# Inner triples spread over the other tiles, and a third buffer for the block diagonal, in a two-layer interaction network

### What is the reference?

```python
def _cin_layer(x_prev, x0, W, b):
    return jnp.einsum('bik,bjk,hij->bhk', x_prev, x0, W) + b[None, :, None]
x1 = _cin_layer(inputs, inputs, W1, b1)      # W1: 128 x 26 x 26
x2 = _cin_layer(x1, inputs, W2, b2)          # W2: 128 x 128 x 26
res = jnp.concatenate([x1, x2], axis=1)
return jnp.sum(res, axis=-1)                 # 512 x 256
```

### What does the change do?

Each tile of the high half gets 2 more rows, each of the low half 8, all of them inner triples, so that the 26 tiles are 128 rows deep; 507 inner rows are left, in 4 tiles. For this `move_high` and `move_low` each issue a second DMA, the inner moves go from 17 to 16 in each chunk, and GpSimd folds the inner coefficients in two parts, the fill first. The batches of tiles become 12, the last ones (26, 29) and (29, 30), and the tiles from 26 on, in place of those from 28 on, use the three-matmul form with a bank of their own. `x_diag` has three buffers in place of two, and the load of a block's diagonal waits for the block three before it.

```diff
-LOW_K, HIGH_K = LOW_MOVED + AA, HIGH_MOVED + BB
-
-INNER = 5
+LOW_PLACE, HIGH_PLACE = LOW_MOVED + AA, HIGH_MOVED + BB
+INNER = 4
 AABB = AA + BB
+FIRST, LAST = 128 - LOW_PLACE, 128 - HIGH_PLACE
+REST = AABB - FIRST - LAST
+A_FILL, A_REST = cut(A_PIECES, 0, FIRST), cut(A_PIECES, FIRST, AA)
+B_REST, B_FILL = cut(B_PIECES, 0, BB - LAST), cut(B_PIECES, BB - LAST, BB)
...
-INNER_ROWS = AABB * HALF
-ROWS = [HIGH_K] * HALF + [LOW_K] * HALF + [128] * (INNER - 1) + [INNER_ROWS - 128 * (INNER - 1)]
+INNER_ROWS = REST * HALF
+ROWS = [128] * S_INNER + [128] * (INNER - 1) + [INNER_ROWS - 128 * (INNER - 1)]
...
-           (26, 28), (28, 30), (30, 31)]
+           (26, 29), (29, 30)]
 SLOTS_OF_PRODS = 3
-APART = 11
+DIAGS = 3
+APART = 10
...
-        x_diag = [sb(f"x_diag{slot}", [128, TB, GB, MC]) for slot in range(2)]
+        x_diag = [sb(f"x_diag{slot}", [128, TB, GB, MC]) for slot in range(DIAGS)]
...
         def move_high(queue, c):
-            queue.dma_start(moments[c][HIGH_MOVED:HIGH_K, MC:MC + HALF, :],
+            queue.dma_start(moments[c][HIGH_MOVED:HIGH_PLACE, MC:MC + HALF, :],
                             moments[c][AA:AA + BB, 0:HALF, :]).then_inc(moved_high[c], 16)
+            queue.dma_start(moments[c][HIGH_PLACE:, MC:MC + HALF, :],
+                            moments[c][1 + AABB - LAST:1 + AABB, MC + HALF:MC + M, :]).then_inc(moved_high[c], 16)
 
         def move_low(queue, c):
-            queue.dma_start(moments[c][LOW_MOVED:LOW_K, HALF:M, :],
+            queue.dma_start(moments[c][LOW_MOVED:LOW_PLACE, HALF:M, :],
                             moments[c][0:AA, 0:HALF, :]).then_inc(moved_low[c], 16)
+            queue.dma_start(moments[c][LOW_PLACE:, HALF:M, :],
+                            moments[c][1:1 + FIRST, MC + HALF:MC + M, :]).then_inc(moved_low[c], 16)
...
             for t in range(2, BLOCKS):
-                sp.wait_ge(filled, BLOCK_FILL[t - 2] + FILLS)
+                sp.wait_ge(filled, BLOCK_FILL[max(t - DIAGS, 0)] + FILLS)
                 load_diag(sp, t, 0, GB, diag_loaded[t])
...
+            fold(nc.gpsimd, FILL_AA, H, A_FILL, HALF, high_y, 1, NB, high_aa)
+            fold(nc.gpsimd, FILL_BB, H, B_FILL, HALF + NA, high_y, NB, 1, high_bb).then_inc(fill_folded, 1)
...
             pe.wait_ge(placed, PLACED)
+            pe.wait_ge(fill_ready, 1)
             pe.wait_ge(sums_ready, 1)
...
                 if u0 == 0:
-                    act.wait_ge(moved_high[c], 16)
+                    act.wait_ge(moved_high[c], 32)
                 if u0 == S_LOW:
-                    act.wait_ge(moved_low[c], 16)
+                    act.wait_ge(moved_low[c], 32)
```

More of the change, by code:

```diff
@@ L46, with cut @@
 B_PIECES = [(0, 6, 0, 0), (6, 5, 0, 1), (11, 1, 5, 0), (12, 4, 0, 2), (16, 2, 4, 0), (18, 3, 0, 3)]
+def cut(pieces, row0, row1):
+    out = []
+    for row, n, p, q in pieces:
+        a, b = max(row, row0), min(row + n, row1)
+        if a < b:
+            out.append((a, b - a, p + a - row, q + a - row))
+    return out
 LOW_MOVED, HIGH_MOVED = LOW_ROWS, HIGH_ROWS
-LOW_K, HIGH_K = LOW_MOVED + AA, HIGH_MOVED + BB
-INNER = 5
+LOW_PLACE, HIGH_PLACE = LOW_MOVED + AA, HIGH_MOVED + BB
+INNER = 4
 AABB = AA + BB
+FIRST, LAST = 128 - LOW_PLACE, 128 - HIGH_PLACE
+REST = AABB - FIRST - LAST
+A_FILL, A_REST = cut(A_PIECES, 0, FIRST), cut(A_PIECES, FIRST, AA)
+B_REST, B_FILL = cut(B_PIECES, 0, BB - LAST), cut(B_PIECES, BB - LAST, BB)
 S_LOW, S_INNER = HALF, 2 * HALF
 SLOTS = S_INNER + INNER
-INNER_ROWS = AABB * HALF
-ROWS = [HIGH_K] * HALF + [LOW_K] * HALF + [128] * (INNER - 1) + [INNER_ROWS - 128 * (INNER - 1)]
+INNER_ROWS = REST * HALF
+ROWS = [128] * S_INNER + [128] * (INNER - 1) + [INNER_ROWS - 128 * (INNER - 1)]
 CHUNK = BATCH // 2
@@ L187, in build @@
         placed = sem("placed")
+        fill_folded = sem("fill_folded")
+        fill_ready = sem("fill_ready")
         inner_folded = sem("inner_folded")
@@ L264, in build @@
         high_bb = d[:, HALF:HALF + NA, high_at + 1 + AA:high_at + 1 + AABB]
-        INNER_AA, INNER_BB = S_INNER * H + NA * AABB, S_INNER * H + AA
+        INNER_AA, INNER_BB = S_INNER * H + NA * REST - FIRST, S_INNER * H + AA - FIRST
+        FILL_AA, FILL_BB = (S_LOW + NA) * H + LOW_PLACE, HIGH_PLACE - (BB - LAST)
         def move_high(queue, c):
-            queue.dma_start(moments[c][HIGH_MOVED:HIGH_K, MC:MC + HALF, :],
+            queue.dma_start(moments[c][HIGH_MOVED:HIGH_PLACE, MC:MC + HALF, :],
                             moments[c][AA:AA + BB, 0:HALF, :]).then_inc(moved_high[c], 16)
+            queue.dma_start(moments[c][HIGH_PLACE:, MC:MC + HALF, :],
+                            moments[c][1 + AABB - LAST:1 + AABB, MC + HALF:MC + M, :]).then_inc(moved_high[c], 16)
         def move_low(queue, c):
-            queue.dma_start(moments[c][LOW_MOVED:LOW_K, HALF:M, :],
+            queue.dma_start(moments[c][LOW_MOVED:LOW_PLACE, HALF:M, :],
                             moments[c][0:AA, 0:HALF, :]).then_inc(moved_low[c], 16)
+            queue.dma_start(moments[c][LOW_PLACE:, HALF:M, :],
+                            moments[c][1:1 + FIRST, MC + HALF:MC + M, :]).then_inc(moved_low[c], 16)
         INNER_MOVES = []
         for third in range(HALF):
-            at, end = AABB * third, AABB * (third + 1)
+            at, end = REST * third, REST * (third + 1)
             while at < end:
                 stop = min(end, (at // 128 + 1) * 128)
-                INNER_MOVES.append((third, at - AABB * third, at, stop - at))
+                INNER_MOVES.append((third, FIRST + at - REST * third, at, stop - at))
                 at = stop
@@ L304, in load_diag @@
                 rows = slice(K * bl, K * (bl + 1))
-                queue.dma_start(x_diag[t % 2][rows, bl % TB, g0:g1, :].rearrange("p g m -> p (g m)"),
+                queue.dma_start(x_diag[t % DIAGS][rows, bl % TB, g0:g1, :].rearrange("p g m -> p (g m)"),
                                 x_cols[rows, (t * GB + g0) * MC:(t * GB + g1) * MC]).then_inc(loaded, 16)
@@ L330, in _ @@
             sp.dma_start(b2_raw[:, :], b2).then_inc(small_loaded, 16)
+            sp.wait_ge(diag_zeroed, 3)
             for t in range(2, BLOCKS):
-                sp.wait_ge(filled, BLOCK_FILL[t - 2] + FILLS)
+                sp.wait_ge(filled, BLOCK_FILL[max(t - DIAGS, 0)] + FILLS)
                 load_diag(sp, t, 0, GB, diag_loaded[t])
@@ L352, in _ @@
             nc.gpsimd.memset(x_diag[1][:, :, :, :], 0.0).then_inc(diag_zeroed, 1)
+            nc.gpsimd.memset(x_diag[2][:, :, :, :], 0.0).then_inc(diag_zeroed, 1)
             pool.wait_ge(w2_lo_ready, len(W2_PARTS))
@@ L357, in _ @@
             nc.gpsimd.memset(s[:, 0:S_LOW, ALONE:HIGH_MOVED], 0.0).then_inc(placed, 1)
-            nc.gpsimd.memset(s[:, 0:S_LOW, HIGH_K:], 0.0).then_inc(placed, 1)
-            nc.gpsimd.memset(s[:, S_LOW:S_INNER, LOW_K:], 0.0).then_inc(placed, 1)
             nc.gpsimd.memset(s[:, SLOTS - 1, ROWS[-1]:], 0.0).then_inc(placed, 1)
             pool.wait_ge(kept, C_FILL + HALF)
-            nc.gpsimd.tensor_copy(s[:, S_LOW:S_LOW + NA, LOW_MOVED:LOW_K], d[:, 0:NA, 0:AA]).then_inc(placed, 1)
-            nc.gpsimd.tensor_copy(s[:, NA:HALF, HIGH_MOVED:HIGH_K], d[:, NA:HALF, AA:AB_AT]).then_inc(placed, 1)
+            nc.gpsimd.tensor_copy(s[:, S_LOW:S_LOW + NA, LOW_MOVED:LOW_PLACE], d[:, 0:NA, 0:AA]).then_inc(placed, 1)
+            nc.gpsimd.tensor_copy(s[:, NA:HALF, HIGH_MOVED:HIGH_PLACE], d[:, NA:HALF, AA:AB_AT]).then_inc(placed, 1)
             nc.gpsimd.tensor_copy(s[:, 0:HALF, 0:1], d[:, 0:HALF, high_at:high_at + 1]).then_inc(placed, 1)
@@ L367, in _ @@
                                   ).then_inc(placed, 1)
[L368 to L375, removed]
+            pairs_at = high_at + 1
+            nc.gpsimd.tensor_copy(s[:, S_LOW:S_LOW + NA, LOW_PLACE:], d[:, HALF:HALF + NA, pairs_at:pairs_at + FIRST]
+                                  ).then_inc(placed, 1)
+            nc.gpsimd.tensor_copy(s[:, NA:HALF, HIGH_PLACE:], d[:, HALF + NA:M, pairs_at + AABB - LAST:pairs_at + AABB]
+                                  ).then_inc(placed, 1)
+            fold(nc.gpsimd, FILL_AA, H, A_FILL, HALF, high_y, 1, NB, high_aa)
+            fold(nc.gpsimd, FILL_BB, H, B_FILL, HALF + NA, high_y, NB, 1, high_bb).then_inc(fill_folded, 1)
+            nc.gpsimd.tensor_copy(sums(S_INNER * H, REST, NA, 0, AA - FIRST),
+                                  d[:, HALF:HALF + NA, pairs_at + FIRST:pairs_at + AA]).then_inc(placed, 1)
+            pool.wait_ge(fill_folded, 1)
+            own(nc.gpsimd, FILL_AA, H, high_aa[:, :, 0:FIRST], NA)
+            own(nc.gpsimd, FILL_BB, H, high_bb, BB - LAST).then_inc(fill_ready, 1)
+            nc.gpsimd.tensor_copy(sums(S_INNER * H + NA * REST, REST, NB, AA - FIRST, BB - LAST),
+                                  d[:, HALF + NA:M, pairs_at + AA:pairs_at + AABB - LAST]).then_inc(placed, 1)
+            fold(nc.gpsimd, INNER_AA, REST, A_REST, HALF, high_y, 1, NB, high_aa)
```

(7 more changed lines are left out.)

### Where does the old version spend its time?

How to read it: one execution, slowest core, us unless ns; L and a number is a source line. 1 busy time by engine, 2 the same in 40 slices (tenths; PEclk the granted TensorE clock), 3 DMA queues, 4 the chain that set the end, 5 groups by cost and what they waited for, 6 DMA issues and landing times.

```text
span 94.8 us, 3153 instructions
## 1 busy us (share of the span) xinstructions
PE 91.0 (96%) x1295; PEld 87.1 (92%) x1295; DVE 76.3 (80%) x203; ACT 66.8 (70%) x137; POOL 32.5 (34%) x72
## 2 busy tenths in 40 slices
PE   5999999999999999999999999999999999999980
PEld 5999999999999999989999999999988889888870
DVE  1798958999999999999999956900779958997631
ACT  4205679999999476689767766768999669980630
POOL 5000000000680996009999996000049900000000
PEclk9999999999999999999999999999999999999999
DMA  2999977243000002617966745000009543122211
GB/s 42 299 276 379 404 283 167 78 88 110 10 0 0 0 7 53 165 26 159 249 116 171 181 150 124 13 0 7 0 0 199 76 94 96 50 62 82 83 55 55
DMA packets 6730, 10.45 MB, mean 110 GB/s; under 512 B 1898, under 2 KB 4975, under 8 KB 6618
## 3 DMA queue, kind: packets, MB, share of 16 engines
q1 hardware_dynamic: 4908, 8.15, 30.7%
q0 software_dynamic: 1344, 1.65, 8.1%
q10 hardware_dynamic: 464, 0.44, 1.8%
HBM read 6.76 MB, written 0.52 MB: 77 GB/s over the span
## 4 chain that ended last, share of the span: by engine, by line
PE 96%; DVE 1%; issue 0%; DVEq 0%
PE ps L549 48%; PE ps L632 14%; PE ps L635 7%; PE ps L535 5%; PE ps L583 5%; PE ps L584 4%; PE ps L585 4%; PE ps L598 4%; PE ps L613 3%; PE ps L641 1%; PE ps L640 1%; PE ps L639 1%; DVE res L516 0%; DVE still L417 0%; DVEq L515 0%
## 5 line engine op out<-in xcount | busy, mean ns | idle before, releaser
L549 PEld LDWEIGHTS ps<-x_diag,prods 64*92 64x92 f32 (+1 forms) x1024 | 45.3, 165 | 0.6 <-issue 0.6
L549 PE MATMUL ps<-x_diag,prods 64*92 64x54 f32 (+1 forms) x1024 | 45.7, 247 | 0.0
L667 ACT ACTIVATE moments<-ps 105x432 f32<-105x432 f32 (+1 forms) x64 | 30.9, 526 | 17.3 <-PE ps L549 17.3
L525 DVE TENSOR_TENSOR value<-moments,value 126x768 fp32r<-126x768 f32 (+3 forms) x20 | 15.9, 847 | 6.4 <-ACT value L706 6.4
L632 PE MATMUL ps<-value,coef_hi 126*128 126x512 f32 (+2 forms) x56 | 20.1, 402 | 0.0
L706 ACT ACTIVATE value<-moments 126x768 fp32r<-126x768 f32 (+3 forms) x20 | 14.2, 762 | 0.6 <-PE ps L635 0.6
L413 DVE TENSOR_TENSOR prods<-x_ring 128x672 f32<-128x672 f32 (+1 forms) x17 | 13.8, 813 | 0.0
L405 DVE TENSOR_TENSOR prods<-x_ring 128x448 f32<-128x448 f32 (+1 forms) x17 | 10.1, 595 | 4.1 <-DMA x_ring<-x_ext 4.1
L632 PEld LDWEIGHTS ps<-value,coef_hi 126*128 126x128 f32 (+2 forms) x56 | 10.5, 187 | 2.4
L683 ACT ACTIVATE d<-ps 128x352 f32<-128x352 f32 x26 | 10.4, 505 | 0.1
L297 POOL DMA_DIRECT2D second<-moments x18 | 9.1, 515 | 0.0
(11 more groups left out here) (64 smaller groups left out, 113.3 us busy)
## 6 DMA issues: line engine op xcount, KB each, us to landing
x_ring<-x_ext SPq DMA_DIRECT2D x7, 288.0 KB, 4.3
x_diag<-x_cols SPq DMA_DIRECT2D x24, 54.0 KB, 2.2
w_raw<-w_t SPq DMA_DIRECT2D x1, 896.0 KB, 8.0
w_raw<-w_t SPq DMA_DIRECT2D x1, 768.0 KB, 7.0
out_t<-res SPq DMA_DIRECT2D x4, 128.0 KB, 1.8
inner<-moments POOLq DMA_DIRECT2D x9, 49.0 KB, 3.9
inner<-moments SPq DMA_DIRECT2D x9, 49.0 KB
u_raw<-w_t SPq DMA_DIRECT2D x1, 384.0 KB, 6.8
```

The lines of the kernel that those rows point to most:

```text
L525: nc.vector.tensor_tensor(place[:, :, 1, :], values(c, u0, u1), place[:, :, 0, :].bitcast(F32), ALU.subtract).then_inc(value_lo_ready, 1)
L549: last = nc.tensor.matmul(bank(n + r)[0:out_rows, i * WIDTH:(i + 1) * WIDTH], prods[t % SLOTS_OF_PRODS][rows, g, columns], x_diag[t % 2][r ...
L667: nc.scalar.activation(moments[t // 4][0:rows, MC * half:MC * (half + 1), b0:b0 + NB_BANK], bank(n)[0:rows, 0:PER_BANK * WIDTH].rearrange( ...
```

### What were the times without the change?

| | |
|---|---|
| time, median of 2 runs (lowest to highest) | 96.8 us (96.16 to 97.44) |
| the profiled execution: time, span | 96.69 us, 94.8 us |
| TensorE busy (matmul) | 91.0 us, 96% of the span |
| VectorE busy | 76.3 us, 80% |
| ScalarE busy | 66.8 us, 70% |
| GpSimd busy | 32.5 us, 34% |
| TensorE's longest wait | 1.1 us, once, at the start |
| granted TensorE clock | 1.0 in all slices |

### Faster or slower?

New time over old: 1.0172, so slower.

The changed kernel takes 97.84 us (median of 11 runs) beside 96.41 us (median of 10) for the kernel before on the same chips: a ratio of 1.0172, 95% interval 1.0129 to 1.0215. It is slower by 1.7%, about 1.6 us. Two runs of the kernel before (107.82 us both) and one of the changed kernel (109.28 us) were slow ones; the ratio leaves them out, the medians do not. The profiled execution took 98.11 us, with a span of 96.1 us in place of 94.8.

The account below looks back on a forecast made before the run. The prediction took TensorE to bound the kernel, its chain covering 96% of the span. 96.8 us less 0.83 us of work plus a 0.4 us wait gave about 96.4 us; it predicted 96.3 us, range 95.3 to 97.3 us.

Parts of the forecast that it names:

- the gain: On TensorE, one of 31 coefficient tiles leaves: one transpose (0.13 us) and its products in two chunks (0.70 us), together 0.83 us.
- the place of the loss: At the end of chunk 1, where TensorE may wait for the first inner batch; 0.4 us taken.
- 0.85 us of slack: Before the change, TensorE reached chunk 1's first inner batch about 0.85 us after it was ready.
- TensorE arriving 0.35 us sooner: At chunk 1's first inner batch, TensorE arrives 0.35 us sooner after the change.
- a first batch of three tiles that costs 0.5 us more: Chunk 1's first inner batch has three tiles instead of two, making it ready about 0.5 us later.
- 20 moves in place of 19 (up to 0.74 us later): At the end of chunk 1, the added move, at 0.74 us each, makes the inner values up to 0.74 us later.
- a wait of 0 to 0.75 us; I take 0.4 us: TensorE at chunk 1's first inner batch: delays up to 1.6 us against 0.85 us of slack; 0.4 us taken.
- the third buffer: Lets loads start earlier, but TensorE did not wait for them, so it was given nothing.
- the way to the slower side: New moves of 2 and 8 partitions land slowly; ScalarE and TensorE stand 1.5 us more, giving about 97.9 us.
- the two stands: ScalarE and TensorE stand at the start of chunk 1 and again at its inner tiles, for 1.5 us more.

### Why was the prediction wrong?

The prediction gave 96.3 us (its sum came to 96.4), with 95.3 to 97.3 as the range, and an 86% chance of within 2%. The time was 97.84 us, outside the range, slower by 1.7% (ratio 1.0172, interval 1.0129 to 1.0215). That it stayed within 2% by its median is no merit of the sum: a larger loss than forecast stood against the gain.

The gain came out about as large as it said. It took 0.83 us for one transpose and one tile's products in each chunk, 0.13 and twice 0.35 us. A tile after the change starts 0.36 us behind the tile before it, and a transpose costs 0.11 us by the starts (31 in 3.51 us, 30 in 3.42). When half of the DMAs that bring chunk 1's inner rows to their tiles (the inner moves) were issued on GpSimd's queue, so that TensorE had no wait at the inner tiles, the rest of the change took 95.59 us, 0.9919 of the kernel before, a gain of 0.7 to 0.8 us.

What it said of the place of the loss held as well: chunk 1's inner tiles, which wait for the moves that SyncE issues one after another. It reckoned with 0.85 us of slack, TensorE arriving 0.35 us sooner, and a first batch of three tiles that costs 0.5 us more. With a first batch of two tiles the kernel took 97.18 us and TensorE followed the landing 0.5 us sooner, so that term had the right size.

The step that failed is the size of the moves' delay: "20 moves in place of 19 (up to 0.74 us later)", and with it "a wait of 0 to 0.75 us; I take 0.4 us". The inner values reached ScalarE at 89.85 us instead of 87.96, 1.89 us later, and the terms then give 1.89 + 0.5 + 0.35 - 0.85 = 1.9 us. The profile shows TensorE waiting 1.67 us, and the first inner product starts about 2 us later than it could: without a wait it follows the products before it by 0.25 us, which gives 89.7 us, and it started at 91.74. The prediction took the delay to follow from the number of issues. It did not: with the two new moves issued by GpSimd instead, SyncE's queue had 18 moves, ended at the same moment (88.55 us beside 88.53), and the kernel took 97.80 us. A start 2 us late, less the gain of 0.83 us, gives 1.2 us more than before; the ratio says 1.6 us, with an interval of 1.2 to 2.1.

The main cause is the two new moves for chunk 1 that fill up the tiles with 2 and 8 rows (the fills): they delay the inner moves behind them. Added alone to the kernel before, with its 31 tiles, its two buffers and its inner moves unchanged, they made it take 98.09 us, ratio 1.0174, as slow as the whole change. They add ten packets of 13,312 bytes to the 49 that the moves of chunk 1 had before, each about 1.1 us (the mean over all 59 is 1.07). The last of these large packets ended 9.90 us after chunk 1's first move instead of 7.80 us, and the third inner move was issued 7.9 us after it instead of 5.6 us. One inner move fewer gave 0.75 us of that back, and a slightly slower pace of the new inner moves of 39 rows (0.782 us each against 0.75) took 0.4 us. The wider first batch puts its 0.5 us on top. With the fills issued on GpSimd's queue, SyncE's own 49 large packets still ended 1.5 us later than before.

Why ten packets cost 2 us on 16 DMA engines, no run here shows directly, since the packets' DMA engines are not in the records. The Trainium skill ("DMA: Bandwidth & Descriptors", section "Why a DMA increments its semaphore by 16 and not by 1") states that a DMA issued by SyncE runs on the largest number of engines, at most 16, that divides its outer dimension, and on the lowest-numbered ones. An estimate by that page: 21 rows go on 7 engines, 28 on 14, and the fills' 2 and 8 rows on 2 and 8, so the first two engines carry 7 of the large packets in place of 5, two more at 1.07 us, or 2.1 us; with each kernel's own mean, 7 at 1.07 less 5 at 1.20 us, it is 1.5 us. The trace has 2.10 us (9.90 less 7.80), at the upper end of that, and a move of 39 rows shows 13 small closing packets, as the page would have it for 13 engines. The estimate is for fills that SyncE issues; for those on GpSimd's queue the cause of the 1.5 us stays open.

The prediction gave the third buffer nothing, since TensorE did not wait for loads. The buffer cost nothing that the runs show: the kernel that took 95.59 us has it, and with two buffers the inner values landed as late (20.12 us after the first move, 20.16 with three). With two buffers the changed kernel took 107 to 111 us: in its profile TensorE waited 2.0 us for the block diagonal, and 1.8 us after that wait its granted clock fell to 0.5 for 20 us. So the buffer pays for something that the rest of the change brings, and the trace of the kernel before could not show that. TensorE's stand of 1.14 us near 14 us was not part of the loss: it is absent from the profile of the kernel with the fills on GpSimd's queue, which took 97.80 us all the same.

Fills that land slowly were named as the way to the slower side, with 97.9 us. That is about the time measured, and the nearest to what happened; but of the two stands it named, at the start of chunk 1 and at its inner tiles, only the second came, and the range (up to 97.3 us) left that way out.

### What carries over to other kernels?

When a change puts a DMA in front of others, do not price it by its issue alone. Look at how many rows the new DMA and those around it have, how long a row's packet takes, and which transfer behind them is waited for last; a few long rows can hold up a whole string of moves, here ten rows by about 2 us. Where a string of small moves on one queue sets the end, let an idle engine issue half of it: that turned 1.7% slower into 0.8% faster here.

### What was not expected of the hardware?

With two buffers for the block diagonal in the changed kernel, a wait of 2.0 us in TensorE that ended at 57.73 us, in otherwise dense work, was followed by a granted clock of 0.5 from about 59.5 to 80 us, although TensorE was busy in all of that time. That the one brought the other about is not shown. That execution took 107.47 us, 9.4 us more than the changed kernel's profiled one. And the length of an issue on SyncE's queue was not a matter of its bytes: 0.42 us for a load of 288 KB of x behind four small loads, 0.74 us for an inner move of 39 KB in the string, and up to 2.97 us for the same kind of move right behind the large ones.
